# A fused attention and MLP pass: its last groups in an order of their own, and the projection ahead of the turned output

## The chip, the core and the metric

The kernel runs on one core of a Trainium2 chip. The core has a matrix engine (TensorE; PE in the rows, PEld its weight loads), a vector engine (VectorE, DVE), an activation engine (ScalarE, ACT), a general engine (GpSimd, POOL) and a queue that issues transfers (SyncE, SP). Each engine runs its own list of instructions in order; engines wait for one another by semaphores. The metric is the device time of one launch in microseconds (us), taken as the median of several runs.

## What is computed

Two transformer layers run over 4 x 1024 tokens of width 128, each with six modulation vectors (shift, scale and gate, twice). The first layer (a state-space convolution and a two-layer windowed attention block) lies ahead of the part that is changed. The second layer is what the changed part computes:

```python
h = layernorm(x) * (1 + ca) + sa
Q, K, V = (h @ W.T).reshape(B, L, 16, 8)          # for W_Q, W_K, W_V
sK = softmax(swapaxes(K, -1, -2), -1)
tran_V = einsum('bldh,blhe->blde', sK, V)         # an 8 x 8 matrix for each token
out = einsum('blhd,blde->blhe', softmax(Q, -1), tran_V)
x = x + ga * out
h = layernorm(x) * (1 + cb) + sb
x = x + gb * mlp(h)                               # 128 -> 512, gelu, 512 -> 128
```

The attention mixes heads within one token, so no token needs another, and the layer can run as a stream over tokens.

## The kernel before, in words

The state-space part and the two windowed layers come first and take about 1000 us. The rest is the fused last pass (`pe_tail`, `act_tail`, `dve_tail` and `pool_tail`, from line 1009 on): the second layer's attention and MLP together, over GROUPS = 8 groups of 512 tokens, each of four tiles of 128. Each engine has a fixed list of stage functions with a lag, and `tail` (line 1029) runs round n = -2 to 9: in round n it calls every stage f with the group n - lag, if there is such a group. So in one round the engine works on up to four groups. The order of the list is the order of the engine's instructions, written out by hand; nothing reorders it later.

One group m passes these stages. DVE's `x2` finishes the input, with channels on partitions. PE's `fwd1` (L1068) turns it to tokens on partitions in four transposes; DVE's `stats1` (L1233, L1238) takes mean and variance; POOL's `rstd1` makes the reciprocal root in four small steps (L1309, L1310, L1312, L1315); ACT's `center1` (L1157) normalises; PE's `back1` (L1074) turns back; ACT's `scaled1` (L1170) modulates; PE's `qkv` (L1087, L1088) projects into PSUM banks 0 to 2. In the next round DVE's `maxima` (L1251, L1257) subtracts the maxima, ACT's `exponentials` (L1185) exponentiates, DVE's `sums` (L1262, L1266) sums and takes reciprocals, DVE and POOL form the products of keys and values (L1040, three tiles on DVE and one on POOL), DVE's `normalised` (L1281, L1285) reduces them to the 8 x 8 matrices, and POOL's `queries` (L1326) and `weighted` (L1334) form the query products, one instruction of 128x1024 for each tile: tiles 0 and 1, then tiles 2 and 3. PE's `summed(i)` (L1098) sums tile i over eight transposes into bank 5, L_SUM. DVE's `residual` (L1294) adds to the stream. Then the MLP: PE's `fwd2` (L1107) turns the stream, DVE's `stats2`, POOL's `rstd2` and ACT's `center2` normalise it (the same lines as above), PE's `back2` (L1113) and ACT's `scaled2` (L1176) follow, PE's `up` (L1121) multiplies into banks 6 and 7 by turns, ACT's `gelus` (L1193) follows tile by tile, PE's `down` (L1128) accumulates in bank 6, ACT's `gated` (L1201) scales, PE's `turn_out` (L1136, L1137) adds and turns the output into bank 5, ACT's `outputs` (L1206) copies it to SBUF, and SP's queue stores it (L1409).

The waits that matter here stand at the head of these functions. Bank 5 is shared by the query sums and the turned output: `summed(0)` of group m waits until `outputs` has copied group m - 2, and `turn_out` of group m waits for the residual of group m + 1, which reads the sums there. Within a round n PE's order is: input n + 1 turned, group n - 2 turned back, sums 2 and 3 of group n - 1, up of n - 2, residual of n - 1 turned, down of n - 2, input n + 1 turned back, output n - 2 turned, projection of n + 1, sums 0 and 1 of group n. ACT has, in a round, `center2`, `values`, `exponentials`, `scaled2`, `gelus`, `center1`, `gated`, `scaled1`, `outputs`. DVE has `maxima`, `stats1`, `sums`, `products`, `residual`, `normalised(0)`, `stats2`, `normalised(1)`, `x2`. POOL has `products`, `rstd1`, `queries`, `weighted(0)`, `rstd2`, `weighted(1)`.

Rounds 8 and 9 only run out: no new group enters, and the stages of groups 6 and 7 follow in the same list order.

Of the kernel before, what the change touches and what calls it, by code (L numbers as in the profile page):

```python
# [13 lines left out]
P = 128  # L14
# [88 lines left out]
g_hs g_tp g_st g_mv g_va g_r g_nb g_x g_tb g_h  # L103
m_gps m_g m_hid m_o m_res
t_x2 t_qkv t_max t_sub t_e t_v t_sum t_rec t_kv t_kvp t_qn t_t0 t_t t_qt t_o t_x3
t_f2 t_b2 t_y t_to t_ob wt_ps wt
bu_t bu_y bd_t bd_y bias_w bb_t bb_y bb_sel bb_ps wc_ps wc wd_ps wd bcol
held qk_nw
""".split()
# [3 lines left out]
def build(nc, a, out):  # L113
    with ExitStack() as ctx:
# [909 lines left out]

        L_Q, L_V, L_N1, L_N2, L_SUM, L_UP = 0, 2, 3, 4, 5, 6

        def rows_of(m):
            return m * BANK // N

        def tail(eng, order, first=-2, last=GROUPS + 2, between=None):  # L1030

            for n in range(first, last):
                if n == -1 and between is not None:
                    between(eng)
                for lag, f in order:
                    if 0 <= n - lag < GROUPS:
                        f(n - lag)

        def key_value(eng, i, m, values, done):
            eng.tensor_tensor(KV[:, i, :, :].rearrange("p (d e) h -> p d e h", e=HD1),  # L1040
                              QKE[:, m % 2, i, D:].rearrange("p (d h) -> p d h", h=H1).unsqueeze(2).to_broadcast([P, HD1, HD1, H1]),
                              values.rearrange("p (e h) -> p e h", h=H1).unsqueeze(1).to_broadcast([P, HD1, HD1, H1]),
                              ALU.mult).then_inc(done, 1)

        def by_softmax(v):
# [5 lines left out]
        def pe_tail(pe):  # L1051
# [39 lines left out]
            def summed(i):  # L1091
                def f(m):
                    if i == 0:
                        within(pe, s.t_ob, 0, m - 1)
                    within(pe, s.t_x3, 0, m)
                    within(pe, s.t_qt, 0, 4 * m + i + 1)
                    for d in range(HD1):
                        x = pe.matmul(PS[:, L_SUM, i * P:(i + 1) * P], QT[:, i, d, :], ident[:, :], start=(d == 0), stop=(d == HD1 - 1),  # L1098
                                      is_transpose=True)
                    x.then_inc(s.t_o, 1)  # L1100
                return f
# [13 lines left out]

            def up(m):
                within(pe, s.ln_h, SS_H, m + 1)
                within(pe, s.t_y, 0, m)
                for j in range(4):
                    within(pe, s.m_g, Q0 * NH, 4 * m + j - 1)  # L1120
                    pe.matmul(PS[:, L_UP + j % 2, :], wu[:, j * P:(j + 1) * P], HF2[:, m % 2, :], start=True, stop=True).then_inc(s.m_gps, 1)  # L1121

            def down(m):
                if m == 0:
# [6 lines left out]
            def turn_out(m):  # L1131
                within(pe, s.t_y, 0, m + 1)
                within(pe, s.t_x3, 0, min(m + 2, GROUPS))
                for i in range(4):
# [2 lines left out]
                    x = pe.matmul(o, YD[:, m % 2, i * P:(i + 1) * P], ident[:, :], start=False, stop=True, is_transpose=True)  # L1137
                x.then_inc(s.t_to, 1)

            tail(pe, ((-1, fwd1), (2, back2), (1, summed(2)), (1, summed(3)), (2, up), (1, fwd2), (2, down), (-1, back1), (2, turn_out),  # L1140
                      (-1, qkv), (0, summed(0)), (0, summed(1))), between=weights)

        def act_tail(act):
            def weights(act):
# [42 lines left out]
            def gelus(m):  # L1187
                if m == 0:
                    act.wait_ge(s.bcol, 2)
                for j in range(4):  # L1190
                    within(act, s.m_gps, Q0 * NH, 4 * m + j + 1)
                    within(act, s.m_o, Q0, m - 1)
                    act.activation(GD[:, m % 2, j, :], PS[:, L_UP + j % 2, :], ACT.Gelu, bias=bcol[:, j:j + 1]).then_inc(s.m_g, 1)  # L1193
                if m + 3 < GROUPS:
                    act.preload_act_table_set("natural_log_exp_and_others")

# [6 lines left out]
            def outputs(m):  # L1203
# [3 lines left out]

            tail(act, ((2, center2), (0, values), (0, exponentials), (2, scaled2), (2, gelus), (-1, center1), (2, gated), (-1, scaled1), (2, outputs)),
                 between=weights)

        def dve_tail(dve):
            def biases(dve):
# [77 lines left out]
            def residual(m):  # L1290
# [4 lines left out]

            tail(dve, ((0, maxima), (-1, stats1), (0, sums), (0, products), (1, residual), (0, normalised(0)), (1, stats2),
                       (0, normalised(1)), (-2, x2)), between=biases)

        def pool_tail(pool):
            def products(m):  # L1300
# [26 lines left out]

            def weighted(j):
                def f(m):
                    within(pool, s.t_qn, 0, m + 1)  # L1330
                    within(pool, s.t_t, 0, 2 * m + j + 1)
                    for i in (2 * j, 2 * j + 1):
                        within(pool, s.t_o, 0, 4 * (m - 1) + i + 1)
                        pool.tensor_tensor(QT[:, i, :, :].rearrange("p d (h e) -> p d h e", e=HD1),  # L1334
                                           QKE[:, m % 2, i, 0:D].rearrange("p (h d) -> p d h", d=HD1).unsqueeze(3).to_broadcast([P, HD1, H1, HD1]),
                                           TT[:, i, :].rearrange("p (d e) -> p d e", e=HD1).unsqueeze(2).to_broadcast([P, HD1, H1, HD1]),
                                           ALU.mult).then_inc(s.t_qt, 1)
                return f

            tail(pool, ((0, products), (-1, rstd1), (0, queries), (0, weighted(0)), (1, rstd2), (0, weighted(1))))  # L1340


        def pool_compose(pool):
# [115 lines left out]
```

## Time and profile before

| | |
|---|---|
| median of 3 runs | 1186.91 us (1185.19 to 1189.93) |
| the profiled execution's own time | 1192.93 us |
| span of the profiled execution | 1191.1 us, 23507 instructions |
| busy, share of the span: PE, DVE, ACT, POOL | 79%, 74%, 50%, 43% |
| mean granted clock of PE | 0.931 of full |

The profile is of one execution. A row of the instructions in order of time gives the start in us from the span's start, the length in us, engine, line, operation, what it writes and reads, the shape and how many were merged; in brackets the engine's idle time ahead of it and what ended that. A merged row ends with its last instruction; the next row of the same engine may begin a little earlier, since instructions overlap at their ends. The granted clock is given as a share of full speed.

### The profile page before, as it was taken

To read this page: it belongs to the slowest core of one execution; us is meant where nothing else is said; L and a number is where in the kernel's file an instruction comes from. 1 tells how busy PE (TensorE), PEld (TensorE's weight loads), DVE (VectorE), ACT (ScalarE), POOL (GpSimd) and SP (SyncE) were. 2 spreads that over 40 slices of the span, in tenths; PEclk is the share of its full clock that TensorE was granted. 3 is DMA by queue.
4 is the path that set the end of the run, shared out by engine and by line. 5 is a ranking of instruction groups with operands and counts; after the bars stand their busy time and mean duration, and the time that the engine had idled before them with its cause. 6 is when DMAs were issued, how large, how long until landed. Compare 5 with 4: busy or idle time off the path is not lost.

```text
span 1191.1 us, 23507 instructions
## 1 busy us (share of the span) xinstructions
PE 946.2 (79%) x7845; PEld 616.6 (52%) x7845; DVE 883.4 (74%) x1713; ACT 599.3 (50%) x1364; POOL 514.0 (43%) x455
## 2 busy tenths in 40 slices
PE   3357369988989888699589989898985996488886
PEld 2346236666666665444156666666664443465553
DVE  3976868888888886365478888888883663989970
ACT  4022636666666666122266666666663332256653
POOL 0999634333333332121133333333341210787870
PEclk9868779999999999599799999999998998699999
DMA  7222201111111111100011111111110000000000
GB/s 222 86 73 91 88 19 28 28 27 27 27 27 27 27 27 28 38 0 1 20 28 28 29 27 28 27 29 27 29 30 9 1 1 0 1 10 13 15 18 18
DMA packets 29075, 38.10 MB, mean 32 GB/s; under 512 B 10003, under 2 KB 17118, under 8 KB 28638
## 3 DMA queue, kind: packets, MB, share of 16 engines
q1 hardware_dynamic: 29022, 37.42, 11.7%
q8 instruction: 30, 0.49, 0.2%
q14 instruction: 23, 0.19, 0.1%
HBM read 18.27 MB, written 2.10 MB: 17 GB/s over the span
## 4 chain that ended last, share of the span: by engine, by line
DVE 31%; PE 23%; POOL 22%; ACT 12%; issue 10%; POOLq 1%; DMA 0%; DVEq 0%; ACTq 0%
POOL arena L838 18%; DVE arena L807 7%; DVE arena L793 7%; PE PS L656 6%; ACT arena L715 3%; ACT arena L719 2%; PE PS L1128 2%; PE PS L908 2%; PE PS L909 2%; PE PS L1087 1%; POOL arena L1334 1%; ACT nrm L740 1%; DVE nrm L789 1%; ACT arena L720 1%; ACT arena L335 1%
## 5 line engine op out<-in xcount | busy, mean ns | idle before, releaser
L838 POOL TENSOR_TENSOR arena<-arena,ropes 128x1024 f32<-128x1024 f32 x64 | 213.0, 3328 | 103.6 <-DVE arena L793 103.6
L751 ACT ACTIVATE arena<-PS,mxs 128x128 f32<-128x128 f32 x512 | 139.3, 383 | 166.9 <-DVE mxs L819 166.9
L828 POOL COPY arena<-XA 64x128 f32 (+1 forms) x64 | 18.3, 285 | 300.4 <-PE PS L649 275.8
L656 PE MATMUL PS<-ident,arena 128*128 128x128 f32 x512 | 72.5, 286 | 57.4 <-DVE arena L807 57.4
L656 PEld LDWEIGHTS PS<-ident,arena 128*128 128x128 f32 x512 | 56.9, 144 | 76.5 <-DVE arena L807 76.5
L807 DVE TENSOR_TENSOR arena<-arena 128x1024 f32<-128x1024 f32 x64 | 78.4, 1225 | 22.8 <-POOL arena L838 22.8
L643 PE MATMUL PS<-wqkv,arena 128*128 128x512 f32 x128 | 75.7, 674 | 19.6 <-DVE arena L793 12.7
L777 DVE TENSOR_REDUCE nrm<-arena 128x16 f32<-128x1024 f32 x64 | 78.1, 1220 | 15.5 <-ACT arena L732 12.9
L800 DVE TENSOR_TENSOR arena<-arena,ropes 128x1024 f32<-128x1024 f32 x64 | 78.4, 1226 | 11.7 <-DVE arena L793 11.2
L819 DVE TENSOR_REDUCE mxs<-PS 128x8 f32<-128x1024 f32 x64 | 77.9, 1217 | 6.7 <-PE PS L672 6.7
L732 ACT ACTIVATE arena<-PS 128x1024 f32<-128x1024 f32 x64 | 68.6, 1073 | 24.6 <-PE PS L644 24.6
L928 ACT ACTIVATE arena<-PS,b1c 128x512 f32<-128x512 f32 (+1 forms) x48 | 32.9, 686 | 94.7 <-PE PS L909 94.7
L793 DVE TENSOR_TENSOR arena<-PS,nrm 128x1024 f32<-128x1024 f32 x64 | 78.4, 1224 | 2.5
L1334 POOL TENSOR_TENSOR arena<-arena 128x1024 f32<-128x1024 f32 x32 | 68.5, 2165 | 23.4 <-issue 20.7
L680 PEld LDWEIGHTS PS<-ident,arena 128*128 128x128 f32 x512 | 56.6, 142 | 41.4 <-issue 41.4
L691 PE MATMUL PS<-arena 128*64 128x65 f32 x2048 | 74.6, 225 | 2.2 <-ACT arena L745 2.2
L691 PEld LDWEIGHTS PS<-arena 128*64 128x64 f32 x2048 | 65.8, 138 | 13.5 <-issue 10.7
L745 ACT ACTIVATE arena<-PS 128x1024 f32<-128x1024 f32 x64 | 65.5, 1024 | 13.9 <-PE PS L680 8.9
L705 PE MATMUL PS<-arena,wo 128*128 128x128 f32 x512 | 70.0, 281 | 3.1 <-DVE arena L772 3.1
L672 PE MATMUL PS<-arena 64*64 64x128 f32 x2048 | 70.7, 275 | 0.0
L672 PEld LDWEIGHTS PS<-arena 64*64 64x64 f32 x2048 | 55.2, 132 | 27.1 <-issue 27.1
L644 PE MATMUL PS<-wqkv,arena 128*128 128x512 f32 x128 | 68.9, 621 | 0.0
(226 smaller groups left out, 2091.2 us busy)
## 6 DMA issues: line engine op xcount, KB each, us to landing
arena<-arena SPq DMA_DIRECT2D x128, 130.0 KB, 2.3
XB<-in_L_ffn_up_weights SPq DMA_DIRECT2D x9, 512.0 KB, 3.7
XB<-in_L_ffn_down_weights SPq DMA_DIRECT2D x9, 512.0 KB, 3.6
arena<-in_L_attn_x SPq DMA_DIRECT2D x2, 1024.0 KB, 6.0
out_x<-arena SPq DMA_DIRECT2D x8, 256.0 KB, 2.3
wqkv<-in_L_ffn_wqkv SPq DMA_DIRECT2D x2, 768.0 KB, 5.1
ropec<-in_rope SPq DMA_DIRECT2D x1, 1024.0 KB, 6.7
wmod<-in_L_wmod SPq DMA_DIRECT2D x2, 384.0 KB
```

The lines of the kernel that those rows point to most:

```text
L643: pe.matmul(PS[:, 0, :], HC[:, par, :], wqkv[:, 0:INNER], start=True, stop=True)
L656: x = pe.transpose(PS[:, 2 + j, hp * P:(hp + 1) * P], QR[:, j, 2 * hp:2 * hp + 2, :], ident[:, :])
L672: x = pe.matmul(PS[o:o + WIN, 4 + w, hp * P:(hp + 1) * P], QH[rows, par, hp, w * WIN:w * WIN + WIN], k, start=False, stop=(hp == PAIRS - 1 ...
L691: x = pe.matmul(PS[WIN * w:WIN * w + WIN, 6 + h // 4, (h % 4) * (DH + 1):(h % 4 + 1) * (DH + 1)], PTs[:, w * PAIRS + h // 2, (h % 2 ^ w) * ...
L751: x = act.activation(EX[:, par, k, :], PS[:, 4 + k // PAIRS, (k % PAIRS) * P:(k % PAIRS + 1) * P], ACT.Exp, bias=mxs[:, k:k + 1])
L777: dve.tensor_reduce(nrm[:, 0, :], SQ.rearrange("p j h d -> p (j h) d"), AX_X, ALU.add).then_inc(s.qk_ss, 1)
L793: dve.tensor_tensor(QN.rearrange("p j h d -> p (j h) d"), PS[:, 0:2, :].rearrange("p j (h d) -> p (j h) d", h=HEADS), nrm[:, 3, :].unsquee ...
L800: dve.tensor_tensor(QC, QN, tab, ALU.mult).then_inc(s.qk_c, 1)
L807: dve.tensor_tensor(QR.rearrange(halves, x=2), QC.rearrange(halves, x=2), QS.rearrange(halves, x=2)[:, :, ::-1, :], ALU.add).then_inc(s.qk ...
L819: dve.tensor_reduce(mxs[:, :], sc, AX_X, ALU.max, negate=True).then_inc(s.mx, 1)
L838: pool.tensor_tensor(QS, QN, tab, ALU.mult).then_inc(s.qk_s, 1)
L1334: pool.tensor_tensor(QT[:, i, :, :].rearrange("p d (h e) -> p d h e", e=HD1), QKE[:, m % 2, i, 0:D].rearrange("p (h d) -> p d h", d=HD1).u ...
```

## The change

The projection is called ahead of the turned output in PE's list. `tail` ends after round 7 on every engine, and what rounds 8 and 9 ran is written out as a list of its own: PE turns the residual of group 7 ahead of the up product of group 6, runs the up product of group 7 ahead of the down product of group 6 and puts it into banks 0 and 1, so that its first two tiles don't wait for a gelu to free a bank; ACT centres and scales group 7 and makes its gelus ahead of gating group 6. Of the query products of group 7, tiles 2 and 3 move from POOL to DVE, with a new semaphore, t_qd, for PE's last two sums. Nothing of the arithmetic changes. The diff, cut to its core (POOL's `weighted` calls the new `weighted_tile` with the operands that it had):

```diff
+        def up_bank(m):
+            return L_UP if m < GROUPS - 1 else L_Q
...
-            for n in range(first, last):
+            for n in range(-2, GROUPS):
...
+        def weighted_tile(eng, m, i, done):
+            eng.tensor_tensor(QT[:, i, :, :].rearrange("p d (h e) -> p d h e", e=HD1),
+                              QKE[:, m % 2, i, 0:D].rearrange("p (h d) -> p d h", d=HD1).unsqueeze(3).to_broadcast([P, HD1, H1, HD1]),
+                              TT[:, i, :].rearrange("p (d e) -> p d e", e=HD1).unsqueeze(2).to_broadcast([P, HD1, H1, HD1]),
+                              ALU.mult).then_inc(done, 1)
...
             def summed(i):
...
-                    within(pe, s.t_qt, 0, 4 * m + i + 1)
+                    if m == GROUPS - 1 and i > 1:
+                        within(pe, s.t_qd, 0, i - 1)
+                    else:
+                        within(pe, s.t_qt, 0, 4 * m + i + 1)
...
             def up(m):
                 within(pe, s.ln_h, SS_H, m + 1)
-                within(pe, s.t_y, 0, m)
+                if m < GROUPS - 1:
+                    within(pe, s.t_y, 0, m)
+                else:
+                    within(pe, s.t_sub, 0, 2 * GROUPS)
                 for j in range(4):
-                    within(pe, s.m_g, Q0 * NH, 4 * m + j - 1)
-                    pe.matmul(PS[:, L_UP + j % 2, :], wu[:, j * P:(j + 1) * P], HF2[:, m % 2, :], start=True, stop=True).then_inc(s.m_gps, 1)
+                    if m < GROUPS - 1 or j > 1:
+                        within(pe, s.m_g, Q0 * NH, 4 * m + j - 1)
+                    pe.matmul(PS[:, up_bank(m) + j % 2, :], wu[:, j * P:(j + 1) * P], HF2[:, m % 2, :], start=True, stop=True).then_inc(s.m_gps, 1)
...
-            tail(pe, ((-1, fwd1), (2, back2), (1, summed(2)), (1, summed(3)), (2, up), (1, fwd2), (2, down), (-1, back1), (2, turn_out),
-                      (-1, qkv), (0, summed(0)), (0, summed(1))), between=weights)
+            tail(pe, ((-1, fwd1), (2, back2), (1, summed(2)), (1, summed(3)), (2, up), (1, fwd2), (2, down), (-1, back1), (-1, qkv),
+                      (2, turn_out), (0, summed(0)), (0, summed(1))), between=weights)
+            m = GROUPS - 1
+            back2(m - 1)
+            summed(2)(m)
+            summed(3)(m)
+            fwd2(m)
+            up(m - 1)
+            back2(m)
+            up(m)
+            down(m - 1)
+            turn_out(m - 1)
+            down(m)
+            turn_out(m)
...
             tail(act, ((2, center2), (0, values), (0, exponentials), (2, scaled2), (2, gelus), (-1, center1), (2, gated), (-1, scaled1), (2, outputs)),
                  between=weights)
+            m = GROUPS - 1
+            center2(m - 1)
+            scaled2(m - 1)
+            gelus(m - 1)
+            center2(m)
+            scaled2(m)
+            gelus(m)
+            gated(m - 1)
+            outputs(m - 1)
+            gated(m)
+            outputs(m)
...
             tail(dve, ((0, maxima), (-1, stats1), (0, sums), (0, products), (1, residual), (0, normalised(0)), (1, stats2),
                        (0, normalised(1)), (-2, x2)), between=biases)
+            m = GROUPS - 1
+            within(dve, s.t_qn, 0, GROUPS)
+            within(dve, s.t_t, 0, 2 * GROUPS)
+            for i in (2, 3):
+                within(dve, s.t_o, 0, 4 * (m - 1) + i + 1)
+                weighted_tile(dve, m, i, s.t_qd)
+            residual(m)
+            stats2(m)
...
             def weighted(j):
                 def f(m):
+                    if m == GROUPS - 1 and j == 1:
+                        return
...
             tail(pool, ((0, products), (-1, rstd1), (0, queries), (0, weighted(0)), (1, rstd2), (0, weighted(1))))
+            rstd2(GROUPS - 1)
```

## Rows read from the trace of the kernel before

**Rows 1.** Instructions in order of time, one round of the loop: start, us, engine, line, operation, [idle before].

```profile
1116.49 0.78 ACT L1201 ACTIVATE arena<-PS,arena,gcol 128x512 f32<-128x512 f32 x1 [1.01 <-PE PS L1128]
...
1117.17 0.77 ACT L1170 ACTIVATE arena<-PS,modc 128x512 f32<-128x512 f32 x1
...
1117.32 0.33 PE L1136 MATMUL PS<-ident,X 128*128 128x128 f32 x1 [0.43 <-ACT arena L1201]
...
1118.25 0.60 PE L1087 MATMUL PS<-wqkvT,arena 128*128 128x256 f32 x2
1118.45 0.60 ACT L1206 ACTIVATE arena<-PS 128x512 f32<-128x512 f32 x1 [0.51 <-PE PS L1137]
...
1120.87 1.91 PE L1098 MATMUL PS<-ident,arena 128*128 128x128 f32 x16
...
1122.62 0.60 PE L1068 MATMUL PS<-ident,X 128*128 128x128 f32 x4
...
1123.60 0.88 DVE L1233 BATCH_NORM_STATS2 arena<-PS 128x6 f32<-128x128 f32 x4
...
1135.05 0.78 ACT L1201 ACTIVATE arena<-PS,arena,gcol 128x512 f32<-128x512 f32 x1 [1.01 <-PE PS L1128]
```

**Rows 2.** A group (busy, mean ns), then single instructions of DVE and POOL.

```profile
L1040 DVE TENSOR_TENSOR arena<-arena,PS 128x1024 f32<-128x1024 f32 x24 | 27.3, 1194 | 0.0
...
304.34 3.39 POOL L838 TENSOR_TENSOR arena<-arena,ropes 128x1024 f32<-128x1024 f32 x1 [1.03 <-DVE arena L793]
...
304.31 1.23 DVE L800 TENSOR_TENSOR arena<-arena,ropes 128x1024 f32<-128x1024 f32 x1 [0.23 <-DVE arena L793]
...
1119.28 0.74 DVE L1226 SCALAR_TENSOR_TENSOR X<-XA,gcol,X 128x512 f32<-128x512 f32 x1
...
1119.60 0.50 POOL L1310 TENSOR_SCALAR arena<-arena 128x4 f32<-128x4 f32 x1
```

**Rows 3.** Instructions of the end in order of time; one row is PE's busy time and clock.

```profile
1152.08 4.24 POOL L1334 TENSOR_TENSOR arena<-arena 128x1024 f32<-128x1024 f32 x2 [4.79 <-issue]
...
1156.72 0.23 POOL L1310 TENSOR_SCALAR arena<-arena 128x4 f32<-128x4 f32 x1
1156.91 1.04 POOL L1312 TENSOR_TENSOR arena<-arena,mhalf 128x4 f32<-128x4 f32 x1
...
1158.33 1.51 ACT L1157 ACTIVATE arena<-PS,arena 128x128 f32<-128x128 f32 x4 [2.16 <-POOL arena L1315]
...
1160.53 1.06 PE L1098 MATMUL PS<-ident,arena 128*128 128x128 f32 x8
1162.63 1.06 PE L1098 MATMUL PS<-ident,arena 128*128 128x128 f32 x8 [1.03 <-POOL arena L1334]
1163.53 3.79 PE L1121 MATMUL PS<-arena,wu 128*128 128x512 f32 x8
...
1163.73 0.75 DVE L1294 SCALAR_TENSOR_TENSOR X<-PS,gcol,X 128x512 f32<-128x512 f32 x1 [7.26 <-PE PS L1098]
...
1167.15 0.60 PE L1107 MATMUL PS<-ident,X 128*128 128x128 f32 x4
...
1167.35 0.69 ACT L1193 ACTIVATE arena<-PS,bcol 128x512 f32<-128x512 f32 x1 [0.17 <-PE PS L1121]
...
1167.59 3.60 PE L1128 MATMUL PS<-arena,wd 128*128 128x512 f32 x8
...
1170.87 0.20 POOL L1315 TENSOR_TENSOR arena<-arena 128x4 f32<-128x4 f32 x1
...
1173.68 1.50 ACT L1157 ACTIVATE arena<-PS,arena 128x128 f32<-128x128 f32 x4
...
1176.76 5.40 PE L1121 MATMUL PS<-arena,wu 128*128 128x512 f32 x8 [0.87 <-ACT arena L1176]
...
1178.00:1179.00 1.00, 1.00 (x2) 0.50 0.00 0
...
1187.77 0.60 ACT L1206 ACTIVATE arena<-PS 128x512 f32<-128x512 f32 x1 [1.18 <-PE PS L1137]
```

More of the change, by code:

```diff
@@ L105 @@
 t_x2 t_qkv t_max t_sub t_e t_v t_sum t_rec t_kv t_kvp t_qn t_t0 t_t t_qt t_o t_x3
-t_f2 t_b2 t_y t_to t_ob wt_ps wt
+t_qd t_f2 t_b2 t_y t_to t_ob wt_ps wt
 bu_t bu_y bd_t bd_y bias_w bb_t bb_y bb_sel bb_ps wc_ps wc wd_ps wd bcol
@@ L1025, in build, with tail @@
         L_Q, L_V, L_N1, L_N2, L_SUM, L_UP = 0, 2, 3, 4, 5, 6
+        def up_bank(m):
+            return L_UP if m < GROUPS - 1 else L_Q
         def rows_of(m):
             return m * BANK // N
-        def tail(eng, order, first=-2, last=GROUPS + 2, between=None):
-            for n in range(first, last):
+        def tail(eng, order, between=None):
+            for n in range(-2, GROUPS):
                 if n == -1 and between is not None:
@@ L1192, in gelus @@
                     within(act, s.m_o, Q0, m - 1)
-                    act.activation(GD[:, m % 2, j, :], PS[:, L_UP + j % 2, :], ACT.Gelu, bias=bcol[:, j:j + 1]).then_inc(s.m_g, 1)
+                    act.activation(GD[:, m % 2, j, :], PS[:, up_bank(m) + j % 2, :], ACT.Gelu, bias=bcol[:, j:j + 1]).then_inc(s.m_g, 1)
                 if m + 3 < GROUPS:
@@ L1333, in f @@
                         within(pool, s.t_o, 0, 4 * (m - 1) + i + 1)
[L1334 to L1337, printed above, removed]
+                        weighted_tile(pool, m, i, s.t_qt)
                 return f
             tail(pool, ((0, products), (-1, rstd1), (0, queries), (0, weighted(0)), (1, rstd2), (0, weighted(1))))
+            rstd2(GROUPS - 1)
         def pool_compose(pool):
```

## The prediction

> **What bounds the kernel now.** I read the page first: the span is 1191.1 us and no engine is full, so the time is a chain, and the change touches only its last fifth. Then I read the chain of waits from 1000 us on, and then the instructions in order of time, for one whole round of the fused pass and for its end.
>
> In a round of the loop [rows 1] the reader should see a ring. ACT gates the down product at 1116.49 and scales the next group's normalised tile right behind it (L1170). PE turns the output (L1136, 1117.32), projects (L1087, 1118.25 to 1120.87) and sums two tiles (L1098, sixteen transposes, 1.75 us); then it turns the next input (L1068, 1122.62). DVE needs that turned input for its first normalisation (L1233, 1123.60), and everything behind that on DVE leads back to the next gating at 1135.05: 18.56 us. The row to notice is L1206: ACT carries the turned output out of PSUM at 1118.45, beside the projection. PE's two sums may write that bank only after it, so today they find it free.
>
> At the end [rows 3] POOL forms the last query products, over 2 us each, and PE's last sum waits for the fourth (1162.63). After that PE's work is strung between ACT steps; the last output leaves PSUM at 1187.77. The second last up product lasts 3.79 us, the last 5.40: the granted clock there is 0.50, that is 1.2 instead of 2.4 GHz. Between the centring at 1173.68 and this product PE had had one turning to do.
>
> **1. Projection ahead of the turned output.** It moves PE work past PE work and issues nothing new, in five rounds (output groups 0 to 4). The projection needs L1170, which is queued on ACT behind the gating, so it can't start at the down product's end. L1170 ends at 1117.17 + 0.77 = 1117.94; with the 0.05 from the gating's end (1117.27) to L1136 (1117.32), the projection starts at 1118.0 instead of 1118.25 [rows 1]. The gain is 0.25.
>
> Now the turned output has the projection in front of it, and the two sums have both, and ACT's copy, in front of them. The projection issues for 2.62 (1118.25 to 1120.87): the turning starts at 1120.62. From there to the copy is 1.13 (1117.32 to 1118.45): 1121.75. The copy lasts 0.60 and its signal 0.05: the sums start at 1122.40 instead of 1120.87. They issue for 1.75: the next input is turned at 1124.15. Its four transposes last 0.60, and with 0.04 for the signal the first normalisation on DVE starts at 1124.79 instead of 1123.60: **1.19 later**; DVE's maxima, which stand ahead of it, come earlier and only leave a longer wait. DVE has one order, so exponential sums, reciprocal, products and residual queue behind it, and with them the next gating: the whole 1.19 returns in the ring. It counts in the four rounds that still turn an input for DVE behind a moved projection (groups 4 to 7); the fifth move has no such input behind it, and I price it at nothing, since ACT's exponential, queued behind the copy and a centring, then holds DVE's sums at about the same place. Sum: 4 × 1.19 = **+4.76**. The other end is the early projection alone, 5 × -0.25 = -1.25, if something hid the delay; the rows show no such slack. The store to DRAM goes with the copy, later by under 5 us; SP's queue holds only these stores here and two output buffers alternate, so no one waits.
>
> **2. Two query products on DVE.** Removed: POOL's last two, 2.12 each [rows 3]. Added: two of the same shape on DVE, which no row has. From below, DVE's product with one operand in PSUM takes 1.19 [rows 2]; from above POOL's own 2.12. I take 1.23, L800, which reads two SBUF tiles as these do. DVE is free at about 1156.5, when POOL ends the first two, so they would be done near 1159, against 1162.5 on POOL. But PE takes them behind the turning back of group 6, which waits for POOL's reciprocal root (L1309 to L1315), and that runs at this very time. Do the two engines stand in each other's way? L838 on POOL, started beside L800, takes 3.39; less 1.23 that is 2.16, like the products alone. And L1310, one of the root's small steps, takes 0.50 beside DVE's L1226 instead of 0.23, ending 0.08 behind it [rows 2, 3]. So the step of 1156.72 waits out the first product and ends near 1157.85; the second product follows to 1159.05, and the root step (1.04), started between, waits for that and ends near 1160.0; the last small step ends at 1160.35. (If POOL had to wait for both products at once, it would be 0.2 more.) Centring starts at 1160.40 instead of 1158.33: **2.07 late**.
>
> DVE's products in L1040 have one operand in PSUM and run beside POOL's without stretch [rows 2]; by that row the 2.07 would be nothing. I follow L838, which has the operands of the new products. The Trainium skill, "SBUF — State Buffer", in its rules on the shared port pair, speaks against the change here: a DVE instruction with two SBUF inputs contends with a GpSimd instruction that reads SBUF and the later one fully blocks, while a DVE instruction with one such input does not contend. By that rule the delay stands, and both L838 and L1040 agree with it.
>
> **3. The run-out, step by step**, on the times of [rows 3], before the shift of part 1. Centring to sums is 1160.53 - 1158.33 = 2.20; eight transposes 0.88; the last eight to the residual 1163.73 - 1162.63 = 1.10: residual at 1164.58 (before: 1163.73). Now the second turning-in waits for it, 0.75 + 0.05, and takes 0.44 ahead of the up product, which covered this wait before: up of group 6 at 1165.82. It issues for 3.62 (1163.53 to 1167.15). ACT's last gelu starts 3.82 behind its start, and 0.60 later the next instruction can go: centring of group 7 at 1170.24. Its root is ready by then: 1165.38 plus the 3.92 from L1107 to the end of L1315, 1169.30. Centring to up product takes 3.08 (1173.68 to 1176.76): 1173.32. Here PE has one turning only, since the down product of group 6 comes later. Up 3.62, down from 1176.94, gating 3.63 later (the down row's 3.60 and a signal) at 1180.57, turning 0.83 later, down of group 7 0.88 behind: 1182.28; gating 1185.91, turning 1186.74, copy 1.13 later: **1187.87**, against 1187.77. That is +0.10 at full clock. The last up product, on other banks, may stand ahead of group 6's down product; but that product, 3.44 of work, is what covered PE's wait for centring, so the new order gives back what it wins.
>
> **The clock.** The 1187.77 holds one slow spell: 5.40 - 3.79 = 1.61. After the change there are two stretches with little for PE: today's wait for POOL's root ahead of group 6's turning back, made 2.07 longer, and 1169.4 to 1173.3, with one turning. The one that went ahead of today's spell was of the second kind. So none, one or two spells, each near 1.6, and nothing reaching from one to another. I take one.
>
> **The sum.** The 1187.77 of before holds its spell, and the 1187.87 is worked out at full clock, so a spell is added: 4.76 + 0.10 + 1.60 = +6.46. The profiled execution took 1192.93 for its span of 1191.1, 6.0 above the median 1186.91; the difference is made within it and put on the median: **1193.4 us**. Half a per cent, about what a measurement of this kernel can tell from no change, is 5.93, so slower begins at 1192.84.
>
> **The rivals.**
> - Two slow spells: 4.76 + 0.10 + 3.2 = +8.06, 1195.0. For it: the one stretch gets 2.07 longer, the other is like the one ahead of today's spell. Against: no row shows that each such stretch brings one. Chance 0.22.
> - No slow spell: +4.86, 1191.8, within the bound. Chance 0.20.
> - No collision at the port: centring at 1158.33, the first stretch is short, and with one spell 6.46 - 2.07 = +4.39, 1191.3. For it L1040, against it L838. Chance 0.10.
> - **Not slower:** the sums find the output bank free. Its place is L1098 behind L1206; the point from which it decides is a first normalisation on DVE at 1123.60, 1.19 earlier than I find. Then the move gives -1.25, and with products that don't collide and full clock the run-out gives 0.10 - 2.07: -3.2, 1183.7. Against: the copy can't precede the turning. Chance 0.08.
> - The forecast, one spell, has 0.40.
>
> **How the numbers follow.** The range, 1189.0 to 1196.0, takes in all cases but the last rival, products at POOL's 2.12 (up to 1.8 more on the root's wait), and a unit or so of scatter between runs. Slower by over 0.5%: two spells nearly whole (0.21), two thirds of the forecast (0.27), under a third of the next two cases (0.06): 0.54. Faster by over 0.5% needs 1181.0, beyond the last rival's 1183.7; of its 0.08 I leave 0.06 for that and for gains I don't see. The rest, 0.40, is within it.
>
> **What the profile would show.** Rounds near 19.75 instead of 18.56; PE's first sum waiting on ACT's copy, and DVE on PE's turned input by over a microsecond, in each round. At the end POOL's second small step stretched to about 1.1 and its root step to 1.9, DVE's products near 1.2 to 1.4, and the granted clock 0.50 behind one stretch. I am wrong if the round stays at 18.5 or shorter (part 1 falls, and the sign with it), if the root's steps keep 0.23 and 1.04 (part 2), or if the run-out, from the last gating of the loop to the last copy, is shorter than now by more than 2 us (part 3).

## The result, and the profile after

The changed kernel is slower. Over eight runs of each its median is 1197.62 us (1192.8 to 1199.49), against 1187.49 (1184.8 to 1193.6) for the kernel before. By the means, 1196.98 and 1187.87, the ratio is 1.0077, 95% interval 1.0052 to 1.0101: +9.1 us, with an interval of 6.2 to 12.0; the medians lie 10.1 apart. The prediction was +6.46 and 1193.4, with a range up to 1196.0: the direction was right, the time lies above the range. The profiled execution of after took 1196.49 for a span of 1194.7.

Spans compare badly here, because the first 1000 us, which the change doesn't touch, differ from one execution to the next: the first maxima on DVE start at 1010.75 in the profile of before and at 1005.98 in that of after. So I measure the fused pass by itself, from the first maxima to the end of the span. **It takes 180.35 before and 188.72 after: +8.37.** It falls into three pieces: to the sixth gating 142.87 and 148.12 (+5.25, the loop), from there to the last copy 34.15 and 37.24 (+3.09, the run-out), and 3.33 and 3.36 for the last store.

First the loop. The instructions of after in order of time, one round (columns as in [rows 1]):

```profile
1115.59 0.78 ACT L1231 ACTIVATE arena<-PS,arena,gcol 128x512 f32<-128x512 f32 x1 [2.12 <-PE PS L1145]
1116.27 0.77 ACT L1200 ACTIVATE arena<-PS,modc 128x512 f32<-128x512 f32 x1
...
1117.09 0.70 PE L1097 MATMUL PS<-wqkvT,arena 128*128 128x256 f32 x2 [1.10 <-ACT arena L1200]
...
1119.81 0.27 PE L1153 MATMUL PS<-ident,X 128*128 128x128 f32 x1
...
1120.01 1.29 DVE L1293 TENSOR_REDUCE arena<-PS 128x64 f32<-128x512 f32 x2 [0.92 <-PE PS L1098]
...
1120.88 0.60 ACT L1236 ACTIVATE arena<-PS 128x512 f32<-128x512 f32 x1 [3.85 <-PE PS L1154]
...
1121.54 1.97 PE L1111 MATMUL PS<-ident,arena 128*128 128x128 f32 x16 [0.69 <-ACT arena L1236]
...
1123.34 0.60 PE L1078 MATMUL PS<-ident,X 128*128 128x128 f32 x4
...
1123.97 0.89 DVE L1275 BATCH_NORM_STATS2 arena<-PS 128x6 f32<-128x128 f32 x4 [1.35 <-PE PS L1078]
...
1135.41 0.78 ACT L1231 ACTIVATE arena<-PS,arena,gcol 128x512 f32<-128x512 f32 x1 [2.13 <-PE PS L1145]
```

The round is 19.82 instead of 18.56. The bracket of L1111 is the new wait: PE stands 0.69 for ACT's copy (L1236), which in [rows 1] was over before PE came to the sums. DVE then waits 1.35 for the turned input (L1275) and starts its first normalisation 8.38 behind the gating, where it was 7.11: 1.27 late. DVE's maxima come early and gain nothing. Four rounds have this length; the fifth, without an input to turn, takes 18.69.

Then the end, the same view:

```profile
1157.03 2.36 DVE L1050 TENSOR_TENSOR arena<-arena 128x1024 f32<-128x1024 f32 x2
1157.19 1.15 POOL L1360 TENSOR_SCALAR arena<-arena 128x4 f32<-128x4 f32 x1
1158.31 1.97 POOL L1362 TENSOR_TENSOR arena<-arena,mhalf 128x4 f32<-128x4 f32 x1
1160.43 0.20 POOL L1365 TENSOR_TENSOR arena<-arena 128x4 f32<-128x4 f32 x1
1160.66 1.50 ACT L1187 ACTIVATE arena<-PS,arena 128x128 f32<-128x128 f32 x4 [4.01 <-POOL arena L1365]
...
1162.22 1.00 PE L1126 MATMUL PS<-ident,arena 128*128 128x128 f32 x4 [3.55 <-ACT arena L1187]
...
1163.01 3.27 PE L1111 MATMUL PS<-ident,arena 128*128 128x128 f32 x16
...
1166.33 0.75 DVE L1336 SCALAR_TENSOR_TENSOR X<-PS,gcol,X 128x512 f32<-128x512 f32 x1 [6.94 <-PE PS L1111]
...
1167.63 3.79 PE L1138 MATMUL PS<-arena,wu 128*128 128x512 f32 x8
...
1173.59 0.65 PE L1126 MATMUL PS<-ident,arena 128*128 128x128 f32 x4 [2.17 <-ACT arena L1187]
...
1175.11 5.40 PE L1138 MATMUL PS<-arena,wu 128*128 128x512 f32 x8 [0.87 <-ACT arena L1206]
...
1191.34 0.60 ACT L1236 ACTIVATE arena<-PS 128x512 f32<-128x512 f32 x1 [1.18 <-PE PS L1154]
```

Two things are to be seen. POOL's root of group 6, four steps on 128x4, takes 1.15 and 1.97 in its second and third step, where it took 0.23 and 1.04 before [rows 3]: it runs beside DVE's two products, 2.36 for both. And PE is slow twice: twenty small instructions (four of L1126 and sixteen sums) behind a wait of 3.55, and the last up product, 5.40 as before. PE's busy time in slices of a microsecond, of the same kernel (columns: window, length, busy time and instructions, granted clock, DMA share, GB/s):

```profile
1161.00:1162.00 1.00, 0.00 (x0) 1.00 0.00 0
1162.00:1163.00 1.00, 0.78 (x4) 0.69 0.00 0
1163.00:1164.00 1.00, 1.00 (x7) 0.50 0.00 0
...
1175.00:1176.00 1.00, 0.89 (x2) 1.00 0.00 0
1176.00:1177.00 1.00, 1.00 (x3) 0.52 0.00 0
1177.00:1178.00 1.00, 1.00 (x3) 0.50 0.00 0
```

Both are slow spells: the granted clock falls from 1.00 to 0.50, 2.4 to 1.2 GHz. The kernel with the run-out alone (below) has the same wait and keeps the full clock; the kernel before has a shorter wait there:

```profile
1156.17 0.66 PE L1126 MATMUL PS<-ident,arena 128*128 128x128 f32 x4 [3.55 <-ACT arena L1187]
...
1158.61 0.75 DVE L1336 SCALAR_TENSOR_TENSOR X<-PS,gcol,X 128x512 f32<-128x512 f32 x1 [5.27 <-PE PS L1111]
```

```profile
1159.89 0.66 PE L1113 MATMUL PS<-ident,arena 128*128 128x128 f32 x4 [1.70 <-ACT arena L1157]
```

The first fence is the run-out alone, the second the kernel before. At full clock L1126 and the sums reach the residual in 2.44 (1156.17 to 1158.61) instead of 4.11 (1162.22 to 1166.33), so the first spell costs 1.67; the second costs 5.40 - 3.79 = 1.61, as before.

### The profile page after: what moved, and what is told of

It is laid out like the page before. It is cut to its first block, busy times and chain, and to the rows that moved or that the text cites. A ratio compares the mean times of both kernels' runs of the same rounds, so it can differ in the third digit from the quotient of the medians.

```text
span 1194.7 us, 23507 instructions
## 1 busy us (share of the span) xinstructions
PE 945.9 (79%) x7845; PEld 619.1 (52%) x7845; DVE 884.2 (74%) x1715; ACT 598.0 (50%) x1364; POOL 511.0 (43%) x453
## 4 chain that ended last, share of the span: by engine, by line
DVE 30%; PE 25%; POOL 21%; ACT 13%; issue 9%; POOLq 1%; DMA 0%; DVEq 0%; ACTq 0%
POOL arena L838 18%; DVE arena L793 7%; DVE arena L807 7%; PE PS L656 6%; ACT arena L715 3%; ACT arena L719 2%; PE PS L1145 2%; PE PS L908 2%; PE PS L909 2%; PE PS L1097 1%; ACT nrm L740 1%; DVE nrm L789 1%; DVE arena L1044 1%; ACT arena L335 1%; DVE nrm L787 1%
## 5 line engine op out<-in xcount | busy, mean ns | idle before, releaser
L838 POOL TENSOR_TENSOR arena<-arena,ropes 128x1024 f32<-128x1024 f32 x64 | 213.0, 3328 | 101.6 <-DVE arena L793 101.6
L1050 POOL TENSOR_TENSOR arena<-arena 128x1024 f32<-128x1024 f32 x30 | 64.1, 2160 | 28.6 <-issue 26.0
```

The source lines that it names most:

```text
L838: pool.tensor_tensor(QS, QN, tab, ALU.mult).then_inc(s.qk_s, 1)
```

## The experiments

Every kernel below computes the whole result, with nothing left out. The table has what each profile shows of the pass; the loop runs from the first maxima to the sixth gating, the run-out from there to the last copy, and the spells are those of the run-out. The last column is the ratio of the times of all runs; a kernel whose interval takes in 1 can't be told from before in time, and what is said of it rests on the pass of its profile.

| kernel | loop | round | run-out | spells in it | pass | time against before, 95% interval |
|---|---|---|---|---|---|---|
| before | 142.87 | 18.56 | 34.15 | last up 5.40 | 180.35 | |
| after | 148.12 | 19.82 | 37.24 | sums; last up 5.40 | 188.72 | 1.0077 (1.0052 to 1.0101) |
| move alone | 148.04 | 19.82 | 35.34 | last up 6.29 | 186.68 | 1.0071 (1.0048 to 1.0094) |
| run-out alone | 142.90 | 18.56 | 35.58 | last up 5.40 | 181.86 | 1.0014 (0.9992 to 1.0037) |
| products behind the root | 148.05 | 19.82 | 33.72 | last up 5.40 | 185.16 | 1.0040 (1.0023 to 1.0056) |
| PE kept busy | 148.00 | 19.82 | 34.08 | none | 185.42 | 1.0036 (1.0015 to 1.0057) |
| own bank | 144.39 | 18.92 | 37.26 | sums; last up 5.40 | 185.00 | 1.0022 (0.9995 to 1.0049) |
| order alone | 142.92 | 18.57 | 33.59 | none | 179.86 | 0.9990 (0.9963 to 1.0017) |
| products alone | 142.94 | 18.57 | 34.59 | last up 5.56 | 180.90 | 1.0005 (0.9979 to 1.0032) |
| rebuilt | 140.95 | 18.18 | 29.23 | none | 173.52 | 0.9938 (0.9912 to 0.9964) |

### The move alone, and the run-out alone

The kernel before with nothing but the move:

```diff
-  ... (2, down), (-1, back1), (2, turn_out), (-1, qkv), (0, summed(0)), (0, summed(1))
+  ... (2, down), (-1, back1), (-1, qkv), (2, turn_out), (0, summed(0)), (0, summed(1))
```

> The kernel before with one edit: the projection ahead of the turned output; the run-out stays as it was. Theory (the move makes PE's first sum wait for ACT's copy out of the shared bank, and with it DVE's first normalisation): rounds of 19.8 us instead of 18.56 four or five times, the fused pass (from DVE's first maxima to the end of the span) longer by 5.1 than before's 180.35, and 1.004 times the time. Rival (the whole loss is in the run-out): rounds of 18.56 and no change.

Instructions of PE in order of time, the move alone (its lines are those of before; L1098 the sums, L1113 and L1121 the turning back and the up product of group 7):

```profile
1156.47 1.97 PE L1098 MATMUL PS<-ident,arena 128*128 128x128 f32 x16 [0.69 <-ACT arena L1206]
...
1175.47 0.94 PE L1113 MATMUL PS<-ident,arena 128*128 128x128 f32 x4 [2.08 <-ACT arena L1157]
...
1177.28 6.29 PE L1121 MATMUL PS<-arena,wu 128*128 128x512 f32 x8 [0.87 <-ACT arena L1176]
```

The loop has the whole loss of after, 148.04 against 148.12, with nothing else changed: **the move costs 1.26 a round.** The run-out is 1.19 longer than before with the same instructions in the same order. That lies in PE's rows above: the turning back is slow already (0.94 instead of 0.66), and the up product takes 6.29 instead of 5.40. The pass is 6.33 longer, where 5.1 was expected; that would be 1.0053 of the time, which lies in the measured interval, as the 1.004 expected doesn't.

The other half is the kernel after with the move undone:

```diff
-  ... (2, down), (-1, back1), (-1, qkv), (2, turn_out), (0, summed(0)), (0, summed(1))
+  ... (2, down), (-1, back1), (2, turn_out), (-1, qkv), (0, summed(0)), (0, summed(1))
```

> The changed kernel with the move undone: the new run-out and DVE's two products on the loop of before. Theory (the run-out loses by POOL's delayed root and two slow spells): rounds of 18.56, the pass longer by about 3.2 than before, 1.003 times the time, granted clock 0.50 twice behind the last round. Rival (the run-out wins what was meant and only the loop loses): the pass shorter than before by 1 to 2.

The round is 18.56 again. The run-out costs 1.43 against before with one spell in each, not the 3.2 expected with two: behind the same wait of 3.55 the clock stayed at 1.00, and the sums took 1.91. The two halves (+6.33 and +1.51) leave 0.53 of the 8.37 to their meeting: of these kernels the first spell, 1.67, comes only where the two are together, and the longer last spell of the move alone, 1.19, doesn't come with the new run-out.

### What makes the round longer: the turned output in a bank of its own

The kernel after, with the turned output in bank 7, which the up product uses, instead of the sums' bank 5 (ACT's copy reads it there, and the last turned output waits for the copy ahead of it):

```diff
             def summed(i):
...
-                    if i == 0:
-                        within(pe, s.t_ob, 0, m - 1)
...
             def up(m):
...
+                    within(pe, s.t_ob, 0, m)
...
             def turn_out(m):
...
-                    o = PS[:, L_SUM, i * P:(i + 1) * P]
+                    o = PS[:, L_UP + 1, i * P:(i + 1) * P]
```

> The changed kernel, but the turned output goes into bank 7 instead of the bank of the query sums, so that PE's first sum no longer waits for ACT's copy (the up product of the next group waits for it). Theory (the copy out of the shared bank is what makes the round long): the turning stays ahead of the sums, DVE's first normalisation is 0.3 late instead of 1.2, rounds of 18.9, the pass about 3.5 to 4 shorter than the changed kernel's 188.7. Rival (the turning itself, standing between projection and sums, is the cost): rounds of 19.5 to 19.8.

Its instructions in order of time, where the sums (L1109) follow the turned output:

```profile
1098.95 0.27 PE L1155 MATMUL PS<-ident,arena 128*128 128x128 f32 x1
1099.06 1.91 PE L1109 MATMUL PS<-ident,arena 128*128 128x128 f32 x16
1099.26 0.60 ACT L1237 ACTIVATE arena<-PS 128x512 f32<-128x512 f32 x1 [3.85 <-PE PS L1155]
```

The sums now start right behind the turning and ahead of the copy, and the round falls to 18.92, the forecast of the bank theory; the pass is 3.72 shorter than after's. So of the 1.26 a round the shared bank makes 0.90. The other 0.36 stay: DVE's first normalisation is still 0.36 late. The turning itself, which still stands ahead of the sums and of DVE's input, explains it; no run takes away the turning alone.

### What makes the run-out longer: the products at the port, and the clock

The kernel after, with DVE's two products held back until POOL has ended the root:

```diff
+            within(dve, s.ln_nb, 4, GROUPS - 1)
             for i in (2, 3):
                 within(dve, s.t_o, 0, 4 * (m - 1) + i + 1)
...
```

> The changed kernel, but DVE begins its two query products only when POOL has finished group 6's reciprocal root. Theory (the two engines block each other at the port): POOL's steps take 0.23 and 1.04 again, centring of group 6 comes 2.1 earlier, PE waits 1.6 instead of 3.55 and the first slow spell is gone, together 3.0 to 3.7 less than the changed kernel's pass of 188.7. Rival (the root is late for another reason, or DVE's products are what PE waits for): the two products now end later, and the pass gets longer by up to 1 or stays.

Its instructions in order of time:

```profile
1154.99 0.23 POOL L1361 TENSOR_SCALAR arena<-arena 128x4 f32<-128x4 f32 x1
1155.18 1.04 POOL L1363 TENSOR_TENSOR arena<-arena,mhalf 128x4 f32<-128x4 f32 x1
...
1156.77 2.36 DVE L1050 TENSOR_TENSOR arena<-arena 128x1024 f32<-128x1024 f32 x2 [2.03 <-POOL arena L1366]
...
1158.16 0.66 PE L1126 MATMUL PS<-ident,arena 128*128 128x128 f32 x4 [1.69 <-ACT arena L1187]
1158.65 1.91 PE L1111 MATMUL PS<-ident,arena 128*128 128x128 f32 x16
```

The root's steps are back at 0.23 and 1.04, and DVE's products take 2.36 as before: they lose nothing by waiting. PE's wait falls from 3.55 to 1.69 and the first spell is gone. The run-out is 3.52 shorter than after's: 1.85 of collision (centring comes 6.56 behind the sixth gating in after, 4.71 before) and 1.67 of spell.

To split these two, the kernel after with PE given idle transposes into a bank that is free, 30, 18 and 7 of them, in front of its waits (nothing reads what they write; the two waits make sure that the bank's last readers are done):

```diff
+            def idle_work(n):
+                within(pe, s.t_kv, 0, 3 * GROUPS)
+                within(pe, s.t_v, 0, GROUPS)
+                for _ in range(n):
+                    pe.transpose(PS[:, L_V, 0:P], ident[:, :], ident[:, :])
...
+            idle_work(30)
             back2(m - 1)
...
+            idle_work(18)
             back2(m)
+            idle_work(7)
             up(m)
```

> The changed kernel with idle work on PE (transposes of the identity into a bank that nobody reads any more): 30 ahead of group 6's turning back, 18 and 7 around group 7's. Theory (two slow spells of PE, 1.2 GHz, cost near 1.6 each on the path): granted clock 1.00 through the run-out, the last up product 3.8 instead of 5.4, the pass 2.5 to 3.2 shorter than the changed kernel's 188.7. Rival (ACT paces this stretch and the spells are hidden): up to 0.5 shorter, or longer by what the idle work puts in front of PE's own.

Instructions of PE in order of time, in this kernel (L1161 is the idle work):

```profile
1158.29 3.44 PE L1161 MATMUL PS<-ident 128*128 128x128 f32 x30
...
1162.02 0.66 PE L1126 MATMUL PS<-ident,arena 128*128 128x128 f32 x4 [0.28 <-ACT arena L1196]
1162.51 1.91 PE L1111 MATMUL PS<-ident,arena 128*128 128x128 f32 x16
...
1173.24 3.89 PE L1138 MATMUL PS<-arena,wu 128*128 128x512 f32 x8
```

POOL's steps still take 1.16 and 1.97, but no spell comes, and the run-out is 34.08, 3.16 less than after's: **the price of the two spells**, 3.28, but for 0.10 in the last up product (3.89). This is also what the new run-out costs at full clock: 34.08, against 34.15 - 1.61 = 32.54 before, an estimate that takes the spell off.

Then the two parts of the new run-out, each without the move. In the first the new orders stand, with all four products on POOL; in the second the old orders stand, with two products on DVE:

```diff
# order alone: the run-out alone, and
-                    if m == GROUPS - 1 and i > 1:
-                        within(pe, s.t_qd, 0, i - 1)
-                    else:
-                        within(pe, s.t_qt, 0, 4 * m + i + 1)
+                    within(pe, s.t_qt, 0, 4 * m + i + 1)
...
-            for i in (2, 3):
-                weighted_tile(dve, m, i, s.t_qd)
...
# products alone: the run-out alone, PE's list being
+            back2(m - 1), summed(2)(m), summed(3)(m), up(m - 1), fwd2(m), down(m - 1), turn_out(m - 1), back2(m), up(m), down(m), turn_out(m)
# and on ACT gated(m - 1), outputs(m - 1) ahead of center2(m)
```

> The new order of the run-out alone: loop of before, and all four query products of group 7 on POOL. Theory: POOL's steps 0.23 and 1.04, no long wait of PE ahead of group 6's turning back, so one slow spell at most; from the sixth gating to the last copy 33.4 at full clock and 35.0 with a spell, against before's 34.15. Rival (DVE's products, not the order, bring the gain): 36 or more.

> DVE's two query products alone: loop and order of the run-out as before. Theory (the products free POOL but delay its root by 2.07): POOL's steps 1.15 and 1.97, residual of group 7 0.85 later than before relative to the sixth gating, from there to the last copy 35.0 with one spell, against before's 34.15. Rival (the products on DVE bring the sums forward as meant): 33.0.

The order alone gives 33.59 without a spell in its profile, 1.05 over before's 32.54 at full clock and close to the 33.4 expected. The products alone give 34.59 with a last up product of 5.56, at full clock 34.59 - (5.56 - 3.79) = 32.82: 0.28 over before, and less than the 35.0 expected, though centring is 1.87 late in it too: PE's last sums no longer wait for POOL's products, 1.03 before [rows 3]. In time neither can be told from before. With the new order and the products behind the root (33.72 with one spell of 1.61) the full-clock run-out is 33.72 - 1.61 = 32.11, an estimate too, against 33.59 for the order alone. So with the new order the products on DVE are worth having: they were only started at the wrong moment.

### Is the second spell an accident?

The run-out alone has after's wait of 3.55, row for row, and no spell behind it; the products alone have it too (3.56). So either the single executions differ, or the kernels do. Both kernels were run twice more, unchanged.

> The kernel after, unchanged, for one more profile: how many slow spells does its run-out take? Theory A, the run decides: PE's wait of 3.55 us ahead of group 6's turning back brings a fall of the granted clock in some executions and not in others, so that of the two looks at this kernel and the two at the run-out alone at least one differs from the profile already taken of the same kernel; the run-out, from the sixth gating to the last copy, is then near 37.2 with two spells, 35.6 with one, 34.0 with none. Theory B, the kernel decides: the same wait behind the moved projection always brings it, so both looks at this kernel show PE L1126 near 1.00 instead of 0.66, PE L1111 near 3.27 instead of 1.91, and a run-out of 37.2. Both expect rounds of 19.82 and root steps of 1.15 and 1.97.

> As the look before it at the same kernel: theory A a run-out of 37.2, 35.6 or 34.0, not the same in all; theory B 37.2 with both spells.

> The kernel after with the move undone, unchanged from the run before of it, whose profile had the 3.55 us wait, no spell behind it and one at the last up product (run-out 35.58). Theory A: a run-out of 37.2, 35.6 or 34.0, not the same in both looks at this kernel and the profile before. Theory B: no spell behind the wait, one at the last up product, 35.6 in both. Rounds 18.56 by both.

> As the look before it at the same kernel: theory A 37.2, 35.6 or 34.0, not the same in all; theory B 35.6.

The second of the two repetitions of after, PE's instructions in order of time:

```profile
1159.01 1.06 PE L1126 MATMUL PS<-ident,arena 128*128 128x128 f32 x4 [3.55 <-ACT arena L1187]
1159.87 3.21 PE L1111 MATMUL PS<-ident,arena 128*128 128x128 f32 x16
...
1171.90 5.40 PE L1138 MATMUL PS<-arena,wu 128*128 128x512 f32 x8 [0.87 <-ACT arena L1206]
```

The first repetition of the run-out alone, the same view:

```profile
1157.49 0.66 PE L1126 MATMUL PS<-ident,arena 128*128 128x128 f32 x4 [3.55 <-ACT arena L1187]
1157.98 1.91 PE L1111 MATMUL PS<-ident,arena 128*128 128x128 f32 x16
...
1168.71 5.40 PE L1138 MATMUL PS<-arena,wu 128*128 128x512 f32 x8 [0.87 <-ACT arena L1206]
```

Theory A falls. After's run-out was 37.24, 37.25 and 37.25, with both spells each time, and the run-out alone took 35.58 three times, with the last spell only. The pass repeats to 0.1 (188.72, 188.66, 188.65; 181.86, 181.78, 181.87), while its start lies anywhere between 1002.33 and 1006.52 in these six. **The two spells belong to the changed kernel.** The first comes behind the long wait where the projection is moved (in after, and in the kernel with a bank of its own, whose wait there is 4.22), and not where it isn't; the second comes in before too.

### A version that beats both

Three things are put right at once: the turned output gets its own bank, the products wait for the root, and the turned output leaves the ring altogether. It goes into the next round, behind that round's first turning-in; ACT scales the next input ahead of gating; and in the run-out the turning back and up product of group 7 stand behind the down product of group 6, so that this covers PE's wait. On ACT the run-out then centres group 7, gates group 6, scales group 7, copies the output of group 6 and makes the gelus of group 7. The diff has the orders alone (ACT's run-out left out); the bank and the wait for the root are those of above.

```diff
-  pe:  (-1, fwd1), (2, back2), ..., (2, down), (-1, back1), (-1, qkv), (2, turn_out), (0, summed(0)), (0, summed(1))
+  pe:  (-1, fwd1), (3, turn_out), (2, back2), ..., (2, down), (-1, back1), (-1, qkv), (0, summed(0)), (0, summed(1))
-  act: (2, center2), (0, values), (0, exponentials), (2, scaled2), (2, gelus), (-1, center1), (2, gated), (-1, scaled1), (2, outputs)
+  act: (2, center2), (0, values), (0, exponentials), (3, outputs), (2, scaled2), (2, gelus), (-1, center1), (-1, scaled1), (2, gated)
...
+            turn_out(m - 2)
             back2(m - 1)
...
             up(m - 1)
-            back2(m)
-            up(m)
             down(m - 1)
+            back2(m)
             turn_out(m - 1)
+            up(m)
             down(m)
```

> A version built on what the runs showed: projection straight behind the turning back of the input, ACT scales for it ahead of gating, the turned output has bank 7 and stands a round later behind the turning of the next input; DVE's products behind POOL's root; in the run-out the down product of group 6 goes between the up product of 6 and the turning back of 7, and ACT centres group 7 ahead of gating 6. Theory: rounds near 18.05, and 28 to 30 from the sixth gating to the last copy; the pass near 172 to 174, 0.993 to 0.995 of before's time. Rival (DVE, busy for 17.3 of 18.56, or another wait takes over): rounds of 18.5 and the pass no shorter than 177.

Instructions of the rebuilt kernel in order of time, a round, and from the end the turning back and the up product of group 7:

```profile
1111.41 0.78 ACT L1202 ACTIVATE arena<-PS,modc 128x512 f32<-128x512 f32 x1 [1.08 <-PE PS L1084]
1112.08 0.77 ACT L1233 ACTIVATE arena<-PS,arena,gcol 128x512 f32<-128x512 f32 x1
1112.24 0.70 PE L1097 MATMUL PS<-wqkvT,arena 128*128 128x256 f32 x2 [0.87 <-ACT arena L1202]
...
1114.96 1.91 PE L1109 MATMUL PS<-ident,arena 128*128 128x128 f32 x16
...
1116.70 0.60 PE L1078 MATMUL PS<-ident,X 128*128 128x128 f32 x4
1117.14 0.27 PE L1154 MATMUL PS<-ident,X 128*128 128x128 f32 x1
...
1165.19 0.60 PE L1124 MATMUL PS<-ident,arena 128*128 128x128 f32 x4
...
1167.15 3.79 PE L1137 MATMUL PS<-arena,wu 128*128 128x512 f32 x8
```

Projection, sums and turning-in stand back to back, with no bracket between them, and the output (L1154) follows behind the sums and DVE's input. The round is 18.18, the run-out 29.23 without a spell, as forecast; the loop gives 1.92 of the gain of 6.83 and the run-out 4.92, and which of the edits gives what wasn't separated. The median is 1180.19, against 1185.91 for before on the same chip; the ratio of the times is 0.9938 (0.9912 to 0.9964), 4.3 to 10.4 us.

## Why the prediction was wrong in size

**The move: right, and somewhat undersized.** The prediction found the place (PE's first sum behind ACT's copy, DVE behind the turned input) and the sign, and took 1.19 in four rounds, 4.76. Measured are 1.26 in four rounds and 0.12 in the fifth, which I had priced at nothing: 5.16 of the loop's 5.25, and the first gating comes 0.10 later, which it did not in the two later profiles of after. The 1.27 on DVE are my 1.19 and 0.09 for the turned output, which starts 4.22 behind the gating where I had 4.13: the projection's first two instructions take 0.70 behind a wait, not the 0.60 of [rows 1]. The early projection's gain of 0.25 was 0.26, measured to its start (1.50 behind the gating, before 1.76), and part of the sum.

**The products: right.** Predicted were a second root step of about 1.1 and a third of 1.9, and products of 1.23; measured are 1.15, 1.97 and 2.36 for the two products. Centring is 1.85 late, where I had 2.07. The waiting with the products undoes it (0.23 and 1.04), so the cause is shown. L838 was the right row and L1040 the wrong one [rows 2]. The Trainium skill's rule on the shared port pair ("SBUF — State Buffer", section "SBUF: two separate sides") holds in these rows: two SBUF inputs on DVE cost POOL's steps on 128x4 up to 0.93 each.

**The run-out at full clock: right.** My 187.87 against 187.77 makes 34.25 for it; the kernel with PE kept busy measures 34.08.

**The clock: the step that failed.** I wrote "none, one or two spells, each near 1.6, and nothing reaching from one to another. I take one." There are two, of 1.67 and 1.61, and they come in three profiles of three. The pass's +8.37 exceeds my +6.46 by 1.91: one spell more, 1.67, and 0.49 in the loop, less some 0.3 at the end, where the collision was smaller than I had it. The rival "two slow spells" gave +8.06 and 1195.0: with what I had I put it at 0.22 and below the forecast, on the ground that no row showed that such a stretch brings a spell. The wait that it named, lengthened from 1.70 to 3.55, is part of the reason: with the wait back at 1.69 the first spell is gone. It isn't the whole, since the run-out alone has the same wait and no spell behind it.

**The range: too narrow at the top.** 1186.91 + 8.37 is 1195.3, inside the range. The median of 1197.62 is 2.3 above that. 0.58 of it is that before's own median rose from 1186.91 to 1187.49 with more runs. The other 1.8 no profile shows: three profiles of after have the same pass to 0.1 and differ by up to 3.1 in where it starts. By the means the two kernels differ by 9.1, 0.7 more than the pass, and the interval of 6.2 to 12.0 takes in 8.37; for every other kernel in the table, too, the interval of the time takes in the difference of the pass. So the 1.8 may be scatter alone. I had allowed "a unit or so of scatter between runs" where before alone spreads over 8.8 (1184.8 to 1193.6).

What stays open is why the wait of 3.55 brings a spell behind the moved projection and none without it. PE's busy share in slices of a microsecond agrees within 0.01 in the two kernels for the 13 us up to the end of that wait (in both it is 0.45 in the fourth slice from the end and 0.00 in the last three, and the granted clock is 1.00). So neither the wait's length nor the work just ahead of it decides alone. What does differ is when the wait comes: it begins 152.6 to 152.7 behind the first maxima in the three profiles of after, and 147.4 to 147.5 in those of the run-out alone and of the products alone. This may be what decides, since the clock's changes keep step with the pass: in all fourteen profiles the granted clock rises 0.6 to 0.9 ahead of the first maxima, and again 33.3 to 33.5 behind them. No run moved the wait in time and changed nothing else, so this is not shown, and the work further back was not tried either.

## What to carry to other kernels

Before work is moved ahead of a stage in an in-order list, look at who writes that stage's PSUM bank next: a copy that was hidden beside the moved work becomes a wait, and in a loop it is paid in every round; a bank of its own gave back 0.90 of the 1.26 here, and only with a place in the round behind what others wait for did the round fall below the old one. A product on another engine is judged by which small instructions run beside it and who waits for them, and one wait put ahead of it can be worth more than the product. A change in the last part of a kernel is measured on that part, when what stands ahead of it varies more than the change is worth.

## What the runs showed that I had not expected

The same wait on PE is followed by half clock or by full clock as the kernel around it goes, and is so reproducibly: 3.55 us of it brought the granted clock to 0.50 in three profiles of three of after, and left it at 1.00 in three of three of the run-out alone, and 3.56 did in the products alone. The cost of one spell is not fixed either: the last up product took 5.40 in before, 5.56 in the products alone and 6.29 in the move alone, by where in the work the clock fell and how long it stayed low (in the move alone six slices of a microsecond are at 0.50, in after's second spell two), and 3.89 in the order alone, where it didn't fall behind waits of 2.17 and 0.87 that brought a spell in after.
